# Batch 1's self attention placed among batch 0's groups, and the last mixture's output products in float32

## The edit

- The order of the attention stage: batch 1's self attention events are placed among batch 0's groups, from the second batch's norm on; the value projection of batch 0 comes earlier.
- Only w1 and w3 of the last mixture are split (2 pieces for each expert, 16 in all, not 24); w2 is loaded into `m_last` as float32 and used so, with the gated products `p` in float32: 8 matmuls per expert for the outputs, not 24. The halves of `p` are gone.
- Three staging places, not two; four experts are split in the attention stage, not three. Low halves: GpSimd makes the first six pieces, VectorE the other ten, eight of them in `ex1`, where GpSimd has no work left.
- In the cross attention the third low half of a group is VectorE's in groups 1, 3 and 7, not in groups 0 to 5; the rest is GpSimd's.

```diff
-M_STAGED = 2
-M_LOADS = {"ex0": (0, M_STAGED), "at": (M_STAGED, 5), "ex1": (5, E1)}
-M_PIECES = {"at": range(0, 3 * 3), "ex1": range(3 * 3, 3 * E1)}
+M_STAGED = 3
+M_KEPT = 4
+M_PIECES = {"at": range(0, 2 * M_KEPT), "ex1": range(2 * M_KEPT, 2 * E1)}
+M_LOW_BY = ["pool" if j < 6 else "dve" for j in range(2 * E1)]
...
+def load_last(core, sp, first, last):
+
+    for e in range(first, last):
+        sp.dma_start(core.m_last[e][:].rearrange("p (c f) -> p c f", f=D),
+                     core.inp["m_w2"][e, :, :].rearrange("(c p) f -> p c f", p=128)).then_inc(core.m_last_in, 16)
...
+def wait_low(core, eng, n):
+
+    for by in ("pool", "dve"):
+        after(eng, core.m_low[by], M_LOW_BY[:n].count(by))
...
-            (6, 1): [("sxr", 0, 0)], (6, 3): [("sx", 0, 0), ("cnorm", 1, 0)], (7, 1): [("sqk", 0, 0)],
-            (7, 3): [("sturn", 0, 0), ("chT", 1, 0)],
-            (8, 2): [("shalf", 0, 0)],
-            (8, 3): [("sq1T", 0, 0), ("skT", 0, 0), ("cnorm", 1, 1), ("smax", 0, 0), ("skT", 0, 1), ("sq1T", 0, 1),
-                     ("chT", 1, 1), ("cwo", 1, 0), ("cwo", 1, 1), ("sln", 1, 0), ("smax", 0, 1), ("sv", 0, 0), ("sq2T", 0, 0),
-                     ("sq1T", 0, 2)]}
+            (6, 1): [("sxr", 0, 0)], (6, 3): [("sx", 0, 0), ("cnorm", 1, 0)], (7, 1): [("sqk", 0, 0), ("sv", 0, 0)],
+            (7, 3): [("sturn", 0, 0), ("chT", 1, 0)], (8, 2): [("shalf", 0, 0)],
+            (8, 3): [("sq1T", 0, 0), ("skT", 0, 0), ("cnorm", 1, 1), ("chT", 1, 1), ("cwo", 1, 0), ("cwo", 1, 1)]}
...
+    order += [("sln", 1, 0), ("smax", 0, 0), ("sq1T", 0, 1), ("sxr", 1, 0), ("skT", 0, 1), ("sx", 1, 0), ("smax", 0, 1),
+              ("sq2T", 0, 0), ("sq1T", 0, 2), ("sqk", 1, 0), ("sst", 0, 0), ("smax", 0, 2), ("sq2T", 0, 1), ("sv", 1, 0),
+              ("sturn", 1, 0), ("sst", 0, 1), ("sq2T", 0, 2), ("shalf", 1, 0), ("sq1T", 0, 3), ("smax", 0, 3), ("spv", 0, 0),
+              ("sq1T", 1, 0), ("skT", 1, 0), ("sst", 0, 2), ("sq2T", 0, 3), ("smax", 1, 0), ("skT", 1, 1), ("spv", 0, 1),
+              ("sq2T", 1, 0), ("sq1T", 1, 1), ("sst", 0, 3), ("smax", 1, 1), ("spv", 0, 2), ("sst", 1, 0), ("sq2T", 1, 1),
+              ("sq1T", 1, 2), ("smax", 1, 2), ("spv", 0, 3), ("sst", 1, 1), ("sout", 0, 0), ("sq2T", 1, 2), ("sq1T", 1, 3),
+              ("smax", 1, 3), ("shT", 0, 0), ("sst", 1, 2), ("spv", 1, 0), ("swo", 0, 0), ("swo", 0, 1), ("sq2T", 1, 3),
+              ("sst", 1, 3), ("spv", 1, 1), ("shn", 0, 0), ("spv", 1, 2), ("srouter", 0, 0), ("spv", 1, 3), ("sout", 1, 0),
+              ("shT", 1, 0), ("swo", 1, 0), ("swo", 1, 1), ("shn", 1, 0), ("srouter", 1, 0)]
...
-M_HIGHS_AFTER = {("cx", 1, 0): 5, ("chigh", 0, 5): 1, ("chigh", 0, 11): 1, ("sq2T", 0, 1): 1, ("sq2T", 0, 2): 1}
-M_LOWS_AFTER = {("cq1T", 0, 0): 4, ("clow", 0, 4): 1, ("clow", 0, 10): 1, ("sxr", 1, 0): 1, ("sturn", 1, 0): 2}
-CLOW_BY = {(g, t): "dve" if t == CT - 1 and g < 6 else "pool" for g in range(B * H1 // HG) for t in range(CT)}
+M_HIGHS_AFTER = {("cx", 1, 0): 4, ("chigh", 0, 5): 1, ("chigh", 0, 11): 1, ("sq2T", 0, 1): 1, ("sq2T", 1, 1): 1}
+M_LOWS_AFTER = {"pool": {("cq1T", 0, 0): 4, ("clow", 0, 4): 1, ("clow", 0, 10): 1},
+                "dve": {("sq1T", 0, 3): 1, ("smax", 1, 3): 1}}
+CLOW_BY = {(g, t): "dve" if t == CT - 1 and g in (1, 3, 7) else "pool" for g in range(B * H1 // HG) for t in range(CT)}
...
-                load_mixture(core, sp, *M_LOADS["at"])
+                load_last(core, sp, 0, M_KEPT)
+                load_mixture(core, sp, M_STAGED, M_KEPT + M_STAGED)
...
-                load_mixture(core, sp, *M_LOADS["ex1"])
+                load_last(core, sp, M_KEPT, E1)
+                load_mixture(core, sp, M_KEPT + M_STAGED, E1)
...
-            @block.gpsimd
-            def _(pool):
-                pool.wait_ge(dve_step, CHOICE_STEPS)
-                for j in M_PIECES["ex1"]:
-                    mixture_low(core, pool, j)
...
-                    after(dve, lo_ready, i - 1)
-                    dve.tensor_tensor(p[:, i % 2, :], zb[i % 2][:, 0:W], g[:, i % 2, :], ALU.mult).then_inc(p_ready, 1)
+                    after(dve, y_written, B * (e - 1))
+                    dve.tensor_tensor(p[:, e % 2, f, :], zb[i % 2][:, 0:W], g[:, i % 2, :], ALU.mult).then_inc(p_ready, 1)
...
                         product(i)
-                        if i >= 1:
-                            low(i - 1)
...
                     if e >= 1:
+                        for j in M_PIECES["ex1"][2 * (e - 1):2 * e]:
+                            mixture_low(core, dve, j)
                         update(e - 1)
...
-                    pe.wait_ge(core.m_low, 3 * e + 3)
-                    pe.wait_ge(lo_ready, FC * (e + 1))
-                    terms = [(f, a, z) for f in range(FC) for a, z in three]
+                    pe.wait_ge(core.m_last_in, 16 * (M_KEPT if e < M_KEPT else E1))
+                    pe.wait_ge(p_ready, FC * (e + 1))
                     for b in range(B):
                         after(pe, x_updated, B * (e - 2) + b + 1)
-                        for q, (f, a, z) in enumerate(terms):
-                            last = pe.matmul(yb[(B * e + b) % 4][0:S, 0:D], split[:, e % 2, a, f, b * S:(b + 1) * S],
-                                             core.m_split[e][:, z, 2, f * D:(f + 1) * D], start=(q == 0),
-                                             stop=(q == len(terms) - 1))
+                        for f in range(FC):
+                            last = pe.matmul(yb[(B * e + b) % 4][0:S, 0:D], p[:, e % 2, f, b * S:(b + 1) * S],
+                                             core.m_last[e][:, f * D:(f + 1) * D], start=(f == 0), stop=(f == FC - 1))
```

More of the change, by code:

```diff
@@ L228, in l0_xattn_stage @@
     core.w_staged = keep("w_staged", [128, STAGES, W0])
-    core.m_staged = core.w_staged[:, 0:STAGES - 1, :].rearrange("p s w -> p (s w)")\
-        .rearrange("p (e n f) -> p e n f", e=M_STAGED, n=3)
+    core.m_staged = core.w_staged[:, 0:M_STAGED, :].rearrange("p e (n f) -> p e n f", n=2)
     core.m_in = [core.stack.enter_context(nc.semaphore(f"m_in{n}")) for n in range(M_STAGED)]
@@ L1100, in _ @@
                 pe.transpose(placeb[0:S, BE:2 * BE], taken[:], idr).then_inc(place_written, 1)
-CHOICE_STEPS = 21
 ARRAYS_AFTER = [13, 17, 21, 25]
@@ L1151, in _ @@
                 sp.dma_start(causal[:], core.inp["causal"]).then_inc(causal_in, 16)
-                for e in range(*M_LOADS["ex0"]):
-                    wait_split(core, sp, E0 - STAGES + e + 1)
+                for e in range(M_STAGED):
+                    wait_split(core, sp, E0 - STAGES + e)
                     load_mixture(core, sp, e, e + 1)
@@ L1340, in place_mixture @@
     for e in range(len(core.m_split), last):
-        core.m_split.append(keep(f"m_split{e}", [128, 2, 3, 2 * F1], F16))
+        core.m_split.append(keep(f"m_split{e}", [128, 2, 2, 2 * F1], F16))
+        core.m_last.append(keep(f"m_last{e}", [128, 2 * F1]))
 def load_mixture(core, sp, first, last):
@@ L1347, in load_mixture @@
         if e >= M_STAGED:
-            sp.wait_ge(core.m_low, 3 * (e - M_STAGED + 1))
-        for n, name in enumerate(("m_w1", "m_w3", "m_w2")):
-            sp.dma_start(core.m_staged[:, e % M_STAGED, n, :].rearrange("p (c f) -> p c f", f=F1 if name != "m_w2" else D),
+            wait_low(core, sp, 2 * (e - M_STAGED + 1))
+        for n, name in enumerate(("m_w1", "m_w3")):
+            sp.dma_start(core.m_staged[:, e % M_STAGED, n, :].rearrange("p (c f) -> p c f", f=F1),
                          core.inp[name][e, :, :].rearrange("(c p) f -> p c f", p=128))\
               .then_inc(core.m_in[e % M_STAGED], 16)
+def load_last(core, sp, first, last):
+    for e in range(first, last):
+        sp.dma_start(core.m_last[e][:].rearrange("p (c f) -> p c f", f=D),
+                     core.inp["m_w2"][e, :, :].rearrange("(c p) f -> p c f", p=128)).then_inc(core.m_last_in, 16)
 def mixture_high(core, eng, j):
-    e, n = divmod(j, 3)
-    eng.wait_ge(core.m_in[e % M_STAGED], 48 * (e // M_STAGED + 1))
+    e, n = divmod(j, 2)
+    eng.wait_ge(core.m_in[e % M_STAGED], 32 * (e // M_STAGED + 1))
     eng.activation(core.m_split[e][:, 0, n, :], core.m_staged[:, e % M_STAGED, n, :], ACT.Copy).then_inc(core.m_high, 1)
+def wait_low(core, eng, n):
+    for by in ("pool", "dve"):
+        after(eng, core.m_low[by], M_LOW_BY[:n].count(by))
 def mixture_low(core, eng, j):
-    e, n = divmod(j, 3)
+    e, n = divmod(j, 2)
     eng.wait_ge(core.m_high, j + 1)
     eng.tensor_tensor(core.m_split[e][:, 1, n, :], core.m_staged[:, e % M_STAGED, n, :], core.m_split[e][:, 0, n, :],
-                      ALU.subtract).then_inc(core.m_low, 1)
+                      ALU.subtract).then_inc(core.m_low[M_LOW_BY[j]], 1)
 def attention_order():
@@ L1565, in _ @@
                 pool.memset(sv[:, :, :, HD1:VW], 1.0).then_inc(ones_made, 1)
-                lows = iter(M_PIECES["at"])
+                lows = iter(j for j in M_PIECES["at"] if M_LOW_BY[j] == "pool")
                 for what, b, j in ATTENTION:
@@ L1572, in _ @@
```

(32 more changed lines are left out.)

## What the kernel has to compute

```python
x = x + gate * cross_attention(layernorm(x), ctx)       # 16 heads of 16, 375 keys
n = layernorm(x)
h = n + attention(rmsnorm(n), wq, wk, wv, wo, freqs)    # causal, rotary, 16 heads of 16, 112 tokens
def moe_ffn(x, router_w, w1, w2, w3):                   # x: rmsnorm(h), E=8 experts, I=512, top 2
    probs = softmax(x @ router_w)
    topv, topi = top_k(probs, 2); topv = topv / sum(topv)
    combine = sum(topv[..., None] * one_hot(topi, 8))
    h1 = einsum('th,ehi->eti', x, w1)
    h3 = einsum('th,ehi->eti', x, w3)
    ye = einsum('eti,eih->eth', silu(h1) * h3, w2)
    return einsum('te,eth->th', combine, ye)
```

## Baseline

| | |
|---|---|
| time, median of 3 runs | 390.94 us (lowest 390.29, highest 407.45) |
| the profiled execution's own time | 391.17 us |
| span of the trace, slowest core | 389.4 us |
| spans of the 8 cores | 386.6 to 389.4 us |
| mean granted TensorE clock of the cores | 0.89 (of 2.4 GHz) |
| busy: PE, PEld, DVE, ACT, POOL | 327.1, 263.7, 238.1, 196.8, 164.0 us |
| attention stage, on TensorE | up to about 320 us |
| last mixture, first matmul | 320.98 us |

### Its profile

The page is one execution under the profiler, slowest core; times in us unless marked ns, Lnnn a source line. Parts: engine busy times, 40 slices in busy tenths (PEclk is TensorE's granted clock), DMA queues, the critical chain, the costliest instruction groups (busy, mean ns, idle before and its releaser), DMA issues. The chain is left out here.

```text
span 389.4 us, 7631 instructions; the slowest of 8 cores (386.6 to 389.4 us)
## 1 busy us (share of the span) xinstructions
PE 327.1 (84%) x2827; PEld 263.7 (68%) x2827; DVE 238.1 (61%) x509; ACT 196.8 (51%) x451; POOL 164.0 (42%) x101
## 2 busy tenths in 40 slices
PE   0988987598499999999999478898698949699996
PEld 0444755465398888898888335665576828699996
DVE  3477774636945465376451358987544526988975
ACT  2276763122265746566473174856354406465561
POOL 2000060400187497696770046856234000756541
PEclk9999999655599999999999857989688957999999
DMA  5999300880036999999995034050000500143500
GB/s 137 251 340 273 109 2 0 212 279 3 0 109 165 295 299 293 340 307 311 347 304 175 1 110 163 0 163 2 2 1 1 163 0 2 35 150 142 164 2 24
DMA packets 37036, 55.25 MB, mean 142 GB/s; under 512 B 2666, under 2 KB 27656, under 8 KB 36872
## 3 DMA queue, kind: packets, MB, share of 16 engines
q1 hardware_dynamic: 36472, 54.53, 46.2%
q10 hardware_dynamic: 528, 0.24, 0.2%
HBM read 53.38 MB, written 0.23 MB: 138 GB/s over the span
## 5 line engine op out<-in xcount | busy, mean ns | idle before, releaser
L775 POOL TENSOR_TENSOR w_first<-w_staged,w_first 128x1024 f16<-128x1024 f32 x32 | 69.1, 2182 | 57.0 <-ACT w_first L766 57.0
L1366 POOL TENSOR_TENSOR m_split<-w_staged,m_split 128x1024 f16<-128x1024 f32 x24 | 51.9, 2173 | 41.4 <-ACT m_split L1359 18.9
L1296 PE MATMUL ex_yb<-w_second,ex_h 128*128 128x256 f32 x256 | 59.2, 384 | 0.3 <-DVE ex_yf L1187 0.3
L1296 PEld LDWEIGHTS ex_yb<-w_second,ex_h 128*128 128x128 f32 x256 | 47.4, 190 | 6.3 <-issue 0.5
L1284 PE MATMUL ex_hid<-ex_xT,w_first 128*128 128x128 f16 x768 | 47.3, 223 | 0.9 <-ACT ex_xT L1228 0.8
L1284 PEld LDWEIGHTS ex_hid<-ex_xT,w_first 128*128 128x128 f16 x768 | 44.7, 100 | 3.6 <-issue 3.2
L1241 ACT ACTIVATE ex_h<-ex_hid,b 128x128 f32<-128x128 f32 x128 | 36.5, 368 | 17.6 <-PE ex_hid L1284 17.6
L1192 DVE SCALAR_TENSOR_TENSOR ex_y<-ex_yf,ex_slot_gate,ex_y 128x256 f16<-128x256 f32 x16 | 31.0, 1937 | 9.3 <-ACT ex_y L1255 9.3
L2048 DVE TENSOR_TENSOR ex_split<-ex_p,ex_split 128x224 f16<-128x224 f32 x32 | 31.8, 995 | 0.2 <-ACT ex_split L2090 0.2
L1187 DVE TENSOR_TENSOR ex_yf<-ex_yb,b 128x256 f32<-128x256 f32 x16 | 6.8, 425 | 40.1 <-PE ex_yb L1296 40.1
L2117 PE MATMUL ex_z<-hT,m_split 128*128 128x224 f16 x192 | 24.8, 268 | 3.2 <-DVE ex_p L2043 3.2
(11 more groups left out here) (342 smaller groups left out, 667.4 us busy)
## 6 DMA issues: line engine op xcount, KB each, us to landing
w_staged<-in_w SPq DMA_DIRECT2D x16, 1024.0 KB, 15.4
w_second<-in_w SPq DMA_DIRECT2D x16, 1024.0 KB, 13.6
w_staged<-in_m_w SPq DMA_DIRECT2D x24, 512.0 KB, 6.2
b<-in_b SPq DMA_DIRECT2D x1, 2048.0 KB, 11.0
xa_wl<-in_w0l SPq DMA_DIRECT2D x1, 768.0 KB, 14.2
k<-khi SPq DMA_DIRECT2D x16, 46.9 KB, 7.4
ctx<-in_ctx SPq DMA_DIRECT2D x2, 281.2 KB
rows<-in_rows SPq DMA_DIRECT2D x1, 544.5 KB, 14.8
```

The lines of the kernel that those rows point to most:

```text
L775: eng.tensor_tensor(core.w_first[:, e % RING, 1, at], core.w_staged[:, e % STAGES, at], core.w_first[:, e % RING, 0, at], ALU.subtract).th ...
L1296: last = pe.matmul(yb[0:SLOTS, 0:D], h[:, e % 2, f, :], core.w_second[:, e % RING, f * D:(f + 1) * D], start=(f == 0), stop=(f == FC - 1))
L1366: eng.tensor_tensor(core.m_split[e][:, 1, n, :], core.m_staged[:, e % M_STAGED, n, :], core.m_split[e][:, 0, n, :], ALU.subtract).then_inc ...
```

## Expected

TensorE was taken to bound the last mixture, except for waits at its start and before the last expert, and to be mostly busy in self attention. 390.9 - 7.5 - 3.9 - 2.5 + 0.5 - 2.5 = 375.0 us, range 368 to 382.

## On the chip

Change in run time: +4.6%.

The changed kernel took 409.5 us (median; 408.2 to 421.1) beside 391.0 us of the kernel before: the ratio is 1.046, 95% interval 1.042 to 1.050, so it is slower by 4.6%. The profiled execution took 408.2 us with a span of 406.5 us on its slowest core.

What follows compares the result with a forecast made beforehand.

Steps and rivals of the forecast that it cites:

- four gains: Output products 7.5 us, wait before the last expert 3.9, start of the mixture 2.5, self attention 2.5, all less.
- 0.5 us of added VectorE work: Last mixture: eight m_split subtractions, estimated 1.2 us each, fall within VectorE's slack and cost 0.5 us.
- The self attention: Attention stage: TensorE's first idle shrinks as VectorE makes the last group's third low half; net gain 2.5 us.
- strongest counter-case: Self attention waits for batch 2's norm and rotation at half clock, about 15 us more, 393 us; slower given 0.02.
- The output products: Last mixture: 64 float32 matmuls at about 14.8 us replace 192 float16 ones at 22.3 us; 7.5 us less.
- The wait before the last expert: Last mixture: the 3.9 us wait (371.98 to 375.84) for ScalarE and a GpSimd low half goes.
- The start of the mixture: Last mixture's start: VectorE's chain shortens with GpSimd idle and product low halves gone; 2.5 us less, half clock unchanged.

## Review

### Why the prediction was wrong

The prediction was 375 us (368 to 382): from 390.9 us, four gains and 0.5 us of added VectorE work. Measured were 409.5 us. The main cause of the loss is the new order of the self attention: it opens idle gaps on TensorE, the decisive one of 2.47 us, behind which the granted clock falls from 1.00 to 0.50 and on some cores stays there for over 40 us. With that and a smaller gap filled by unused matmuls the kernel took 397.1 us, not 409.0 us, on the same chip. With the second gap alone filled no core stayed low; with the first alone filled three of eight still did.

**The self attention: forecast 2.5 us less, measured 15.4 us more on the slowest core.** This is the step that turned the sign. From batch 0's query and key projection to the mixture all eight cores took 51.3 us before. After the change cores that got the clock back after 3.4 us took 54.6 us, and others up to 66.7 us: 12.1 us more for the same waits, at a mean clock of 0.60 in this stretch where it was 0.83. The 3.3 us that the quicker cores lose are mostly the clock as well. The order lets TensorE wait for batch 1's norm (1.8 to 2.1 us) and for a copy that VectorE makes only after batch 1's rotation (2.47 us), but with both waits filled, and the real work waiting as long, the best cores took 51.5 us. The order gained nothing even then: the filled kernel had a mean clock of 0.88 in this stretch, where it was 0.79 before the change, and was no faster there, so the waits themselves have a price too, which the higher clock paid. The prediction named this path, clock kept at half through the self attention and 15 us more, as its strongest counter-case, with its size nearly right, and gave "slower" only 0.02. What it left out was to follow VectorE's order as well as TensorE's: batch 1's rotation, 3.6 us of VectorE's time line with its halves, went ahead of a copy that batch 0's fourth group needed, while in the old order it stands behind the last of these copies; both can be read from the order of the events. With the order put back and the rest of the change kept, cores 4 to 7 were at 51.0 to 51.2 us again; with the order alone in the kernel before they took 59.9 to 68.9 us.

The forecast gain was expected at TensorE's wait for the last low half of the cross attention. That wait did shrink when VectorE made the half, from 2.60 us (before) to 1.4 us. But a wait of 1.5 to 1.6 us for the heads of the cross attention opened behind it, where matmuls of batch 0's self attention had stood in the old order.

The Trainium skill, page "TensorE: Matmul & The Clock Gate", section "Part 1: The HAM clock gate", says that the clock is set by how busy TensorE has been recently. The traces agree where the clock falls behind the gap and where filling the gap keeps it up. For the time after the fall they don't agree simply: TensorE's busy time is 9.47 of 10 us at a clock of 0.50, for 20 us on end, and the clock isn't given back.

**The output products: forecast 7.5 us less, measured 6.5 us more.** The price was right and the count wrong. The rows of the first mixture show 256 float32 matmuls in 59.2 us, 0.23 us each; the forecast took 64 of them for the last mixture, the number of calls in the code. But 16 experts with 8 calls each are 128 calls, so every float32 call is two matmul instructions in the trace. The last mixture has 64 calls, that is 128 instructions, and they took 28.8 us, against 22.3 us for the 192 float16 ones. Per expert, from the first output matmul to the next matmul behind them, that is 3.46 us (16 instructions) against 2.62 us (24). The Trainium skill, page "FP8 and Floating Point Precision", section "TensorE Precision Notes", gives true float32 four passes through the array. The trace agrees: a call takes 3.46 / 8 = 0.43 us and a float16 matmul of the same 256 columns 2.62 / 24 = 0.11 us. Three float16 products in place of one float32 call were thus cheaper on TensorE here by a quarter.

**The wait before the last expert: forecast 3.9 us less, there were 0.7 us to gain.** The 3.9 us were the length of a chain of work that runs from 371.98 to 375.84 us through ScalarE and GpSimd, but TensorE worked for most of it, at the outputs of the expert before. Its timeline in the kernel before shows it:

```profile
372.37 2.78 PE L2129 MATMUL ex_y<-m_split,ex_split 128*112 128x256 f16 x24
375.84 0.75 PE L2117 MATMUL ex_u<-hT,m_split 128*128 128x224 f16 x6 [0.68 <-POOL m_split L1366]
```

**The start of the mixture: forecast 2.5 us less, measured 4.6 us less on the slowest core and 3.5 us where the clock was as before.** The mechanism held, and the clock added to it. From the first matmul to the first outputs it was 336.27 - 320.98 = 15.3 us before, with two waits of 2.15 and 1.01 us for VectorE's products, and 347.84 - 337.11 = 10.7 us after, without them. On this core the clock was back at 1.00 after 2.7 us, before the change after 5.3 us; core 2 of the changed kernel, with the clock back as late as before, took 11.8 us. The prediction had taken the half clock at the start as unchanged. VectorE's update of the tokens took 0.75 us where it had taken 2.73 us beside a busy GpSimd, and the low halves of the products are gone. VectorE's eight m_split subtractions took 1.22 us each, as estimated (1.2 us), and TensorE never waited for them, so the 0.5 us put down for them were not lost.

```profile
L1379 DVE TENSOR_TENSOR m_split<-w_staged,m_split 128x1024 f16<-128x1024 f32 x8 | 9.4, 1217 | 0.0
...
L2033 DVE SCALAR_TENSOR_TENSOR x_tokens<-base,gate_tanh,x_tokens 112x512 f32<-112x512 f32 x1 | 0.8, 751 | 0.0
```

**The sum as it was.** In the mixture: 8 x 0.84 = 6.7 us more for the outputs, 4.6 us less at the start, 0.7 us less before the last expert, 1.4 us more by these terms where 69.4 - 68.4 = 1.0 us was measured on the slowest core (2.0 us more on cores whose clock came back as late as before). In the self attention 15.4 us more, ahead of it 0.7 us more: 17.1 us between the two spans, 389.4 and 406.5 us. The kernel with both gaps filled was still slower than the kernel before: on its slowest core 5.5 us, of which 1.2 us lay ahead of the self attention, 2.0 us in it and 2.3 us in the mixture.

**What stays open.** Why one core gets the clock back within a few microseconds and another not for 40 us, with the same instructions in the same order, isn't settled. The slow cores were other ones in other executions, so it isn't a property of a core. It goes with what came ahead: in the two traces of the changed kernel eight cores had been at half clock for 10 to 14 us on end and then at 1.00 for 7 us before they fell at the 2.47 us gap, and seven of them stayed low; the other eight had had two falls of 3.4 us each instead, and none of them stayed low. Why the clock stays low is not shown. No order was tried that fills the second gap with useful work, such as batch 0's first value products ahead of the fourth group's maximum.

### What to carry to other kernels

Before events of one chain are put among those of another, follow the new order on every engine that works through the same list: a long vector operation moved forward delays the short copy behind it, and TensorE's gap may cost far more than its length through the clock (here, behind a gap of 2.47 us, 12 us on the slow cores). Read the span and clock of all cores, since a single core with a low clock sets the time. Count instructions as the trace does before you multiply by a row's mean, and take a wait from TensorE's own idle time and not from the length of the chain that led to it.

### What the runs showed of the hardware

- A gap of 2.47 us on TensorE, with busy time on both sides, was followed by a fall of the granted clock from 1.00 to 0.50, on each core of both traces of the changed kernel; on seven of the sixteen it stayed at 0.50 into the mixture, 41 to 44 us, while TensorE was busy for up to 9.47 of 10 us.
- With an earlier gap of 1.8 to 2.1 us filled, the same gap of 2.47 us was followed by a fall on four cores of eight only; on the other four the clock stayed at 1.00 (core 4: 288 to 300 us).
- In the kernel before, the clock fell to 0.50 on every core in a gap of 2.60 us that ended at 273 to 276 us, and was back at 1.00 after 10 us.
- Two groups of unused matmuls, 1.87 and 2.29 us long, kept it at 1.00 from 290 to 310 us (core 4), and made the whole kernel 12 us faster: 397.1 against 409.0 us.
- In the mixture the clock came back to 1.00 after 2.7 us of matmuls in a row on core 1 (six matmuls in 1.28 us at 337.11, in 0.57 us from 340.29) and after 5.4 us on core 2, from the same 0.50 that core 1 had kept for 30 us of self attention.
- A float32 matmul call of 256 columns is two instructions in the trace and takes 0.43 us at a clock of 1.00, four times a float16 one.
